# Ten of 16 pairs' h made from x^T, with the means sent through HBM, and four slots of statistics

## What was changed

Pairs 0 to 5 are made as before. For pairs 6 to 15 (TURNED = 6) the host hands over x^T as well (xh); it is loaded beside x, and x is read only for its moments. The means of a pair go from SBUF to HBM and come back a step later as one row spread over all partitions (mbc); VectorE subtracts them from x^T, and relu reads the result in SBUF. TensorE makes no transposes for these pairs. Moments of pairs from 6 on are taken in step t for t+5 instead of t+4, with four slots of statistics in place of two; x and w2 get two slots each in place of three. The res tile moves to another place in SBUF.

```diff
-XRING = 3
+XRING = 2
 EPS = 1e-5
+
+TURNED = 6
+
+STATS = 4
...
-        bn = sb("bn", [P, 2, 2, 6])
-        mv = sb("mv", [P, 2, 2, 2])
-        sd = sb("sd", [P, 2, 2])
-        r0 = sb("r0", [P, 2, 2])
-        nwt = sb("nwt", [P, 2, 4, 2])
-        rstd = sb("rstd", [P, 2, 2])
+        bn = sb("bn", [P, STATS, 2, 6])
+        mv = sb("mv", [P, STATS, 2, 2])
+        sd = sb("sd", [P, STATS, 2])
+        r0 = sb("r0", [P, STATS, 2])
+        nwt = sb("nwt", [P, STATS, 4, 2])
+        rstd = sb("rstd", [P, STATS, 2])
...
+            xT = vb("xT", [P, 2, FH, 2 * P])
+            mbc = vb("mbc", [P, 2, 2 * P])
...
+        means = nc.dram_tensor("means", (PAIRS, P, 2), f32).ap()
...
+        def centred_T(s):
+
+            return hT[s % 2] if s < TURNED else xc[:, s % 2]
...
             def load_x(s):
+                if s >= XRING:
+                    if s < TURNED + XRING:
+                        sp.wait_ge(xc_ready, s - XRING + 1)
+                    else:
+                        sp.wait_ge(bn_ready, s - XRING + 1)
                 sp.dma_start(X[:, s % XRING], xn[s]).then_inc(x_loaded[s % XRING], 16)
 
+            def load_xT(s):
+                if s >= TURNED + 2:
+                    sp.wait_ge(xc_ready, s - 1)
+                sp.dma_start(xT[:, s % 2], xh[s]).then_inc(xT_loaded[s % 2], 16)
+
             def load_w2(s):
+                if s >= XRING:
+                    sp.wait_ge(vf_ready, s - XRING + 1)
                 sp.dma_start(w2s[:, s % XRING], w2[s]).then_inc(w2_loaded[s % XRING], 16)
...
+            load_w2(1)
             load_x(2)
-            load_w2(1)
             sp.wait_ge(w1L_ready, 1)
             sp.wait_ge(w3L_ready, 1)
             load_chunk(2)
-            load_w2(2)
-            for s in range(XRING, PAIRS):
-                sp.wait_ge(xc_ready, s - XRING + 1)
-                load_x(s)
-                sp.wait_ge(vf_ready, s - XRING + 1)
-                load_w2(s)
+            load_x(3)
+            for s in range(3, PAIRS):
                 sp.wait_ge(aL_ready, 2 * (before(s) + 1))
                 load_chunk(s)
+                if s < TURNED - 1:
+                    load_x(s + 1)
+                load_w2(s - 1)
+                if TURNED <= s + 2 < PAIRS:
+                    load_x(s + 2)
+                if s >= TURNED:
+                    load_xT(s)
+            load_w2(PAIRS - 1)
...
+            invert_root(1)
             for s in range(PAIRS):
-                if s + 1 < PAIRS:
-                    invert_root(s + 1)
+                if s + 2 < PAIRS:
+                    invert_root(s + 2)
...
             def h_high(s):
-                act.wait_ge(hT_ready, s + 1)
+                if s < TURNED:
+                    act.wait_ge(hT_ready, s + 1)
+                else:
+                    act.wait_ge(xc_ready, s + 1)
                 if s >= 2:
                     act.wait_ge(vP_ready, s - 1)
-                nc.scalar.activation(hH[:, s % 2], hT[s % 2], ACT.Relu).then_inc(hH_ready, 1)
+                nc.scalar.activation(hH[:, s % 2], centred_T(s), ACT.Relu).then_inc(hH_ready, 1)
+
+            def send_means(s):
+                act.wait_ge(mv_ready, s + 1)
+                act.dma_start(means[s], mv[:, s % STATS, 0]).then_inc(mean_stored[s % 2], 16)
+
+            def spread_means(s):
+                act.wait_ge(mean_stored[s % 2], 16 * ((s - TURNED) // 2 + 1))
+                if s >= TURNED + 2:
+                    act.wait_ge(xc_ready, s - 1)
+                act.dma_start(mbc[:, s % 2], means[s].rearrange("p k -> (p k)").partition_broadcast(P))\
+                    .then_inc(mbc_loaded[s % 2], 16)
...
+                if t >= 1 and t + 2 < PAIRS:
+                    h_high(t + 2)
                 if 1 < t + 1 < PAIRS:
-                    if t + 2 < PAIRS:
-                        h_high(t + 2)
                     v_high(t + 1)
                 a_high(t + 2)
+                if TURNED <= t + 5 < PAIRS:
+                    send_means(t + 5)
+                if TURNED <= t + 4 < PAIRS:
+                    spread_means(t + 4)
                 if t + 1 in FAST:
                     t_high(t + 1)
                 if t - 2 in FAST:
                     t4_high(t - 2)
-                if t + 4 < PAIRS:
+                if t + 4 < TURNED:
                     deviation(t + 4)
+                if TURNED <= t + 5 < PAIRS:
+                    deviation(t + 5)
...
+            def aggregate(s):
+                b = s % STATS
+                dve.wait_ge(bn_ready, s + 1)
+                if s >= STATS:
+                    dve.wait_ge(rstd_ready, s - STATS + 1)
+                if s >= TURNED + STATS:
+                    dve.wait_ge(mean_stored[s % 2], 16 * ((s - STATS - TURNED) // 2 + 1))
+                for k in range(2):
+                    last = nc.vector.bn_aggr(mv[:, b, :, k], bn[:, b, k, :])
+                last.then_inc(mv_ready, 1)
+
             def centre(s):
+
                 b = s % 2
-                dve.wait_ge(bn_ready, s + 1)
-                if s >= 2:
-                    dve.wait_ge(rstd_ready, s - 1)
-                for k in range(2):
-                    last = nc.vector.bn_aggr(mv[:, b, k, :], bn[:, b, k, :])
-                last.then_inc(mv_ready, 1)
+                aggregate(s)
                 if s >= 2:
                     dve.wait_ge(hT_ready, s - 1)
                 dve.wait_ge(mv_ready, s + 1)
                 for k in range(2):
-                    last = nc.vector.tensor_scalar(xc[:, b, k], X[:, s % XRING, k], mv[:, b, k, 0:1], None, ALU.subtract)
+                    last = nc.vector.tensor_scalar(xc[:, b, k], X[:, s % XRING, k], mv[:, s % STATS, 0, k:k + 1], None, ALU.subtract)
                 last.then_inc(xc_ready, 1)
+
+            def centre_T(s):
+
+                b = s % 2
+                n = 16 * ((s - TURNED) // 2 + 1)
+                dve.wait_ge(xT_loaded[b], n)
+                dve.wait_ge(mbc_loaded[b], n)
+                if s < TURNED + 2:
+                    dve.wait_ge(hT_ready, s - 1)
+                row = mbc[:, b].rearrange("q (p k) -> q k p", k=2).unsqueeze(1).to_broadcast([P, FH, 2, P])
+                nc.vector.tensor_tensor(centred_T(s).rearrange("q f (k p) -> q f k p", k=2),
+                                        xT[:, b].rearrange("q f (k p) -> q f k p", k=2), row, ALU.subtract)                    .then_inc(xc_ready, 1)
...
+                if t > 1 and t + 2 < PAIRS:
+                    h_low(t + 2)
                 if 1 < t + 1 < PAIRS:
-                    if t > 1 and t + 2 < PAIRS:
-                        h_low(t + 2)
                     v_low(t + 1)
-                if t + 4 < PAIRS:
+                if t + 4 < TURNED:
                     centre(t + 4)
+                if TURNED <= t + 5 < PAIRS:
+                    moments(t + 5)
+                    aggregate(t + 5)
                 if t < PAIRS - 1:
                     a_low(t + 2)
                 if t == 0:
                     h_low(3)
+                if TURNED <= t + 3 < PAIRS:
+                    centre_T(t + 3)
                 if t + 1 in FAST:
                     t_low(t + 1)
                 if t - 2 in FAST:
                     t4_low(t - 2)
                 if t + 2 < PAIRS:
                     v_full(t + 2)
-                if t + 4 < PAIRS:
+                if t + 4 < TURNED:
                     invert(t + 4)
+                if TURNED <= t + 5 < PAIRS:
+                    invert(t + 5)
...
-                if t + 2 < PAIRS:
+                if t + 2 < TURNED:
                     transpose(t + 2)
...
+        "xh": np.ascontiguousarray(x.reshape(2, PAIRS, P, FH, P).transpose(1, 4, 3, 0, 2)).reshape(PAIRS, P, FH, 2 * P),
```

More of the change, by code:

```diff
@@ L59, in before, with build @@
     return max((m for m in range(max(n - 4, 0), n) if place(m) == place(n)), default=None)
-def build(nc, xn, xt, adj, xg, w1, w2, w3, bias, out):
+def build(nc, xn, xh, xt, adj, xg, w1, w2, w3, bias, out):
     f32 = mybir.dt.float32
@@ L96, in build @@
         aL = sb("aL", [P, 3, 4, G], f32r)
-        res = sb("res", [P, 4, G])
         bias_s = sb("bias_s", [P, FH])
@@ L128, in build @@
         S = sb("S", [P, 4, G])
+        res = sb("res", [P, 4, G])
         E = S
+        means = nc.dram_tensor("means", (PAIRS, P, 2), f32).ap()
         acc = ctx.enter_context(nc.psum_tensor("acc", [P, 8, G], f32))
@@ L139, in build @@
         raw_loaded = [sem(f"raw_loaded{i}") for i in range(4)]
+        xT_loaded = [sem(f"xT_loaded{i}") for i in range(2)]
+        mean_stored = [sem(f"mean_stored{i}") for i in range(2)]
+        mbc_loaded = [sem(f"mbc_loaded{i}") for i in range(2)]
         xg_half_loaded, res_loaded = sem("xg_half_loaded"), sem("res_loaded")
@@ L236, in invert_root @@
             def invert_root(s):
-                b = s % 2
-                var, r = mv[:, b, :, 1], r0[:, b]
+                b = s % STATS
+                var, r = mv[:, b, 1], r0[:, b]
                 half, r15, sq, cube = (nwt[:, b, k, :] for k in range(4))
```

(38 more changed lines are left out.)

## The computation

```python
h = jnp.maximum(_layernorm(x, axis=-1), 0.0)      # x: 4096 x 256
support = jnp.concatenate((adj @ h, adj, x_l), axis=1)   # adj: 4096 x 4096, x_l: 4096 x 256
out = x + support @ weight + bias                 # weight: (256 + 4096 + 256) x 256
```

## Where the time went without the edit

| | before |
|---|---|
| time, median of 3 (lowest, highest) | 401.67 us (401.35, 402.31) |
| the profiled execution: time, span | 401.42 us, 399.6 us |
| granted clock of TensorE, mean | 0.998 |
| PE, DVE, ACT, POOL busy | 393.8, 339.0, 197.9, 50.8 us |
| chain that ended last | PE 90%, DVE 5%, DMA 3% |
| PE waits in the first 125 us | 1.5 us for ident, 0.2 each for hH, hL, aL |
| transposes, L687 | 64, busy 9.7 us |
| xc (L456), two of 128x256 together, and one S (L415) of 128x512, on DVE | 0.62 us, 0.69 us |
| statistics of one pair: bn (L441), mv (L450), r (L461) | 0.73 + 0.24 + 0.15 us |
| issue to landing: X, w2s, adj | 5.4, 2.8, 5.0 us (6.3, 6.6, 6.6 in the first 40 us) |
| issue of x(4), x(5) | 14.20, 21.19 us |
| DMA share: 60 to 70, 70 to 80 us | 0.45, 0.90 |

### Profiler output for the unedited kernel

One profiled execution on the slowest core, in us unless ns is written; L12 is line 12 of the kernel. 1 busy time (PEld: TensorE's weight loads), 2 busy tenths in 40 slices (PEclk: granted clock), 3 DMA queues, 4 the chain that ended last, 5 costly groups with the idle time before them and its releaser, 6 DMA issues.

```text
span 399.6 us, 4893 instructions
## 1 busy us (share of the span) xinstructions
PE 393.8 (99%) x1840; PEld 326.6 (82%) x1840; DVE 339.0 (85%) x384; ACT 197.9 (50%) x168; POOL 50.8 (13%) x143
## 2 busy tenths in 40 slices
PE   8999999999999999999999999999999999999996
PEld 7888888888888888888888888888888888888884
DVE  3999988888776988889976999889886999889884
ACT  4554543643637655454483355455481455475520
POOL 3185413632500000000000100000000100000000
PEclk9999999999999999999999999999999999999999
DMA  7958564874626997545556697635663996525202
GB/s 256 411 204 311 215 261 159 318 261 165 231 105 235 285 410 284 198 168 206 216 195 226 147 364 278 265 105 212 221 259 151 232 372 239 210 105 215 102 0 105
DMA packets 16134, 88.91 MB, mean 222 GB/s; under 512 B 1856, under 2 KB 1856, under 8 KB 6976
## 3 DMA queue, kind: packets, MB, share of 16 engines
q1 hardware_dynamic: 15120, 80.48, 53.6%
q0 software_dynamic: 704, 7.34, 6.9%
q10 hardware_dynamic: 288, 0.79, 0.7%
HBM read 84.41 MB, written 7.34 MB: 230 GB/s over the span
## 4 chain that ended last, share of the span: by engine, by line
PE 90%; DVE 5%; DMA 3%; issue 1%; ACT 0%; SPq 0%; ACTq 0%; DVEq 0%
PE acc L597 28%; PE acc L598 28%; PE acc L601 28%; DMA raw<-xg 2%; PE acc L706 1%; PE acc L701 1%; PE acc L702 1%; DMA X<-xn 1%; PE acc L687 1%; DVE bn L441 1%; DVE aL L423 1%; DVE hL L465 1%; DVE vf L478 1%; DVE aL L435 1%; DVE xc L456 0%
## 5 line engine op out<-in xcount | busy, mean ns | idle before, releaser
L597 PE MATMUL acc<-aH,V 128*128 128x512 f32 x448 | 176.8, 395 | 0.0
L598 PE MATMUL acc<-aH,V 128*128 128x512 f32 x448 | 175.4, 391 | 0.0
L308 ACT ACTIVATE aH<-raw 128x2048 fp32r<-128x2048 f32 (+1 forms) x67 | 118.1, 1762 | 70.4 <-PE acc L601 70.0
L423 DVE TENSOR_TENSOR aL<-raw,aH 128x2048 fp32r<-128x2048 f32 (+1 forms) x67 | 139.3, 2095 | 9.5 <-ACT aH L308 9.5
L601 PE MATMUL acc<-aL,V 128*128 128x512 f32 x448 | 128.4, 391 | 0.2 <-DVE aL L423 0.2
L601 PEld LDWEIGHTS acc<-aL,V 128*128 128x128 f32 x448 | 84.0, 188 | 18.9 <-DVE aL L423 0.6
L597 PEld LDWEIGHTS acc<-aH,V 128*128 128x128 f32 x448 | 84.2, 188 | 17.6 <-issue 0.2
L598 PEld LDWEIGHTS acc<-aH,V 128*128 128x128 f32 x448 | 84.2, 188 | 17.3
L312 ACT ACTIVATE aH<-S 128x2048 fp32r<-128x2048 f32 x24 | 46.1, 1919 | 48.6 <-PE acc L601 31.0
L429 DVE TENSOR_TENSOR aL<-S,aH 128x2048 fp32r<-128x2048 f32 x24 | 54.9, 2289 | 11.9 <-ACT aH L312 11.9
L412 DVE TENSOR_TENSOR S<-raw 128x1024 f32<-128x1024 f32 x24 | 29.4, 1226 | 4.5 <-DMA raw<-adj 2.2
(11 more groups left out here) (62 smaller groups left out, 264.2 us busy)
## 6 DMA issues: line engine op xcount, KB each, us to landing
raw<-adj SPq DMA_DIRECT2D x64, 1024.0 KB, 5.0
X<-xn SPq DMA_DIRECT2D x16, 256.0 KB, 5.4
w2s<-w SPq DMA_DIRECT2D x16, 256.0 KB, 2.8
raw<-xg SPq DMA_DIRECT2D x3, 1024.0 KB, 6.3
out<-res POOLq DMA_DIRECT2D x3, 1024.0 KB, 8.4
res<-xt POOLq DMA_DIRECT2D x1, 1024.0 KB, 7.6
out<-res SPq DMA_DIRECT2D x4, 256.0 KB, 2.5
raw<-xg ACTq DMA_DIRECT2D x1, 512.0 KB, 6.8
```

Source lines behind the costliest of these rows:

```text
L308: nc.scalar.activation(high_of(g)[:, 0:blocks], raw_of(c)[:, 0:blocks], ACT.Copy).then_inc(aH_ready, 2)
L423: nc.vector.tensor_tensor(low_of(g)[:, 0:blocks], raw_of(c)[:, 0:blocks], high_of(g)[:, 0:blocks].bitcast(f32), ALU.subtract).then_inc(aL_ ...
L597: nc.tensor.matmul(acc[:, bank], weights[0], high_of(g)[:, b], start=first, stop=False)
L598: return nc.tensor.matmul(acc[:, bank], weights[1], high_of(g)[:, b], start=False, stop=False)
```

## Measured

The edit cost 0.87% of the run time.

The kernel became slower by 0.9%: 405.55 us, median of 4 runs (404.33 to 406.52), against 401.64 us, also of 4 runs. The ratio is 1.0087, 95% interval 1.0062 to 1.0112.

The account below looks back on a forecast made before the run. TensorE was taken to bound the kernel: 401.7 us, less 4.3 for spared transposes, plus 1.0 of new waits at the start, gives 398.4 us. Range 397.1 to 401.0 in 8 of 10 cases; faster 0.87, within 0.2% 0.06, slower 0.07.

Parts of the forecast that it names:

- TensorE bounds the kernel, and what it is spared comes off the end: From 40 us on TensorE is always busy and has 90% of the span in the chain of waits; savings shorten the kernel.
- 0.43 us a pair, 4.3 us in all: TensorE, pairs 6 to 15: four transposes fewer save 0.35 us and a shorter next matmul 0.08; 4.3 us for ten.
- One subtraction of 0.69 us for two of 0.62 us together: VectorE: one subtraction over 512 elements replaces two; busy about 92% in the steady part, results ready microseconds ahead of use.
- The means have a full step for each transfer, the DMA engines are 45 to 90% busy, so no wait is expected there: Each of the means' two transfers has about 7 us; x^T adds 256 KB a pair; no wait expected.
- 1.0 us for the start, from x with two slots and from a second pair's statistics: New TensorE waits of 1.0 us: 1.1 us more VectorE statistics in step 1, and x(4), x(5), x(7) arriving tightly.
- The way to a slower time: the transfers of the means outlast their steps, and ScalarE stands in its queue: ScalarE waits ahead of aH, 0.8 us in each of ten steps, giving 406.4 us; slower had chance 0.07.

## Review

### Why the prediction missed

The change makes h of ten pairs from a host-made x^T: TensorE loses its transposes, and the means go to HBM and come back as a broadcast. 398.4 us was forecast, with faster at 0.87; it became 405.55 us from 401.64.

**The main cause of the outcome is the store of the means to HBM**, 128 packets of 8 bytes for each pair. Without the store and the broadcast the kernel took 398.62 us, 3.0 less than before; with the broadcast alone 399.02; with the store alone 406.69. So the store costs 6.5 us beside the broadcast and about 8 us by itself. While it is in use, large packets on the same engines stall: with the store alone 100 of 1280 packets of 8 KB took over 1.5 us, with the broadcast alone 3 of 1523. The 1 MB chunks of adj then land in 8.5 us instead of 5.0, x in 9.4 instead of 5.7, VectorE waits 11.1 us for x instead of 4.4, and TensorE's step grows from the 6.88 us it can do to as much as 9.55. That longest step falls where a 1 MB copy by GpSimd is also under way, which holds up no step without the store.

What is shown is that the store causes this, not by which mechanism inside an engine. The number of packets is not enough: the broadcast has 128 a pair too, of 1 KB, and costs 0.4 us. The Trainium skill, "DMA: Bandwidth & Descriptors", section "Specifications", says that transfers need at least 512 bytes for line rate, and that the engine does read-modify-write below that; that is said of the small transfer itself, and no run here shows it: the 8-byte packets took 0.009 us each, the stalled ones are those of 8 KB, and no run varied the size of the packets. The same page, section "Issuing engines are not separate DMA queues", says that DMAs of all issuing engines run on the same 16 DMA engines and interleave. By that, a store from ScalarE's queue could hold up the loads from SyncE's, and the landings say that it does.

Step by step:

- *TensorE bounds the kernel, and what it is spared comes off the end.* True as long as the others keep up. With neither store nor broadcast the steps from pair 7 on are 6.88 us against 7.38 before.
- *0.43 us a pair, 4.3 us in all.* Slightly low: an undisturbed step wins 0.50 us. With neither store nor broadcast that is 4.5 us over the nine steps to pairs 7 to 15; the step to pair 6 gave its 0.50 us only with GpSimd's old order.
- *One subtraction of 0.69 us for two of 0.62 us together.* It took 0.68 us.
- *The means have a full step for each transfer, the DMA engines are 45 to 90% busy, so no wait is expected there.* This is the step that failed. The means mostly did land within their step (6.3 and 6.4 us in the median). But the transfer was judged by its own latency and its bytes, and not by what its packets do to others: the share of the DMA engines rose from 0.61 to 0.97 between 45 and 115 us while the rate rose only from 223 to 270 GB/s. With store and broadcast gone it was 0.75 at 271 GB/s. The term was put at nothing, and it measured 6.9 us.
- *1.0 us for the start, from x with two slots and from a second pair's statistics.* Mis-sized, and from the wrong place. By the projection of pair 6 about 2.1 us were lost (52.5 us instead of 50.4). x(4) and x(5) were not waited for, and x(7) 1.07 us by VectorE. The early loss came from GpSimd, which now makes rstd of pair s+2 before it combines T of pair s. That delayed T, ScalarE waited 4.1 us for it ahead of hH, and TensorE 1.3 us. With that order alone put back the projection of pair 6 started at 49.5 us instead of 52.5 (50.4 before), though the whole still took 405.43 us: the steps after it lost as much more, in the profiled run 12.81 us for the step to pair 11, and why they did is not shown.
- *The way to a slower time: the transfers of the means outlast their steps, and ScalarE stands in its queue.* The traffic was rightly suspected, and the mechanism was wrong. The longest transfer of means took 9.4 us, more than a step, and ScalarE waited 3.7 us in all for stores to land. But with the store alone, where no engine waits for one, the time was 406.69 us all the same. The 406.4 us that the prediction gave for this way is close to the 405.55 measured by luck. More slots would not have helped: with three slots for x, asked for a pair earlier, the time was 405.45 us, the wait for x fell from 11.1 to 2.8 us, and 7.4 us of waiting for the broadcast came in its place.

That 398.62 us with neither store nor broadcast is close to the 398.4 us forecast is partly chance: the steps saved a little more than the 4.3 us and the start cost nearly 2 us, not 1.0, and the two errors cancel. Open is how much the kernel would take with GpSimd's order put back and no store; that was not tried. Open is also how much of the stall hangs on the packets' size and how much on HBM as their target, and how much of the loss needs GpSimd's 1 MB copy beside it.

### What to carry to other kernels

Cost a small DMA by what shares the engines with it, and by a run with it left out, not by its bytes or its own landing: 1 KB a step, in packets of 8 bytes to HBM, cost 6.5 us or more here, while the load of 256 KB of x^T beside it left every step at its 6.88 us. A hidden transfer still has a price where the stream beside it is what feeds the bound engine. Where an in-order queue is rearranged to work further ahead (GpSimd here), look for what now stands behind it, who waits for that, and beside which operation of another engine it now falls.

### What the runs showed of the hardware

- **A DMA share near 1 was not a rate near the peak.** After the change the 16 engines were busy 0.97 of the time at 270 GB/s between 45 and 115 us; without store and broadcast 0.75 gave 271 GB/s. The share is made up of the times of the packets, and the mean packet of 8 KB took 0.534 us instead of 0.358: a stalled packet counts as busy.
- **A long wait of TensorE costs more than its length.** In the kernel before with the means sent and used by nobody, TensorE waited 4.65 us for hL at 51 to 55.8 us. Windows of that kernel (stretch, length, busy us of PE, PEld, DVE, ACT, POOL; granted clock, DMA share, GB/s):

```profile
52.00:54.00 2.00, 0.00 (x0) 0.00 (x0) 0.00 (x0) 0.00 (x0) 0.00 (x0) 0.81 1.02 399
54.00:56.00 2.00, 0.23 (x1) 0.24 (x2) 1.64 (x4) 0.00 (x0) 0.00 (x0) 0.50 1.04 432
56.00:58.00 2.00, 2.00 (x9) 1.97 (x10) 1.89 (x6) 0.29 (x1) 0.00 (x0) 0.50 0.54 200
58.00:60.00 2.00, 2.00 (x6) 1.55 (x5) 2.00 (x3) 0.00 (x0) 0.00 (x0) 0.50 0.23 66
60.00:62.00 2.00, 2.00 (x12) 1.63 (x12) 1.37 (x5) 0.00 (x0) 0.93 (x5) 0.98 0.17 20
```

  The granted clock fell to 0.50, the lower level of 1.2 GHz, and TensorE worked at it for some 4 us more. The step took 14.26 us: 7.38, the wait of 4.65, and 2.2 more. With the store alone a wait of 5.07 us for aL, up to 92.8 us, was followed by a clock of 0.50 from 94 to 96 us and 1.00 from 96 us on, and that step took 13.12 us: 6.88, the wait, and 1.2 more.
- **A small GpSimd operation beside a large one of VectorE stretched fivefold.** After the change T's operation of 128x128 took 2.50 us at 24.45 us, while VectorE ran the 128x2048 subtraction of aL (24.09 us, 2.54 us long); its neighbours took 0.45 to 0.50 us. In the kernel before, T was finished by then, and the operation that fell beside aL was one of 128x2, which took 2.12 us instead of 0.19. The Trainium skill, "GPSIMD Engine Reference", section "1. Specifications", says that GpSimd shares its SBUF interfaces with VectorE and contends with VectorE instructions that have two SBUF inputs, as this one has (raw and aH); the rows agree.
